# Layer norms of the routed layers: more of the scaling on ScalarE, kept rows written straight to their array, padding zeroed by a DMA

### What is the reference?

```python
x = x + 0.5 * moe(_layernorm(x), ...)          # norm 0, routed layer: top 2 of 8 experts, capacity 1024
x = x + mamba(_layernorm(x), ...)              # norm 1, state space layer
x = x + 0.5 * moe(_layernorm(x), ...)          # norm 2, the same routed layer again
x = x + 0.5 * soft_moe(_layernorm(x), ...)     # norm 3, soft mixture of 64 experts
x = x + gated_linear_attention(_layernorm(x), ...)
x = x + 0.5 * soft_moe(_layernorm(x), ...)

def _layernorm(x, axis=-1, eps=1e-05):
    m = jnp.mean(x, axis=axis, keepdims=True)
    v = jnp.var(x, axis=axis, keepdims=True)
    return (x - m) / jnp.sqrt(v + eps)
```

### What was edited?

The diff, cut to its core. `KEPT` is (0, 2, 3), `PER_CHUNK` 4, `CHUNKS` 8, `LOW` 121. In norms 0 and 2 DVE scales chunk 0 and ACT the chunks 1 to 7, as X times rstd plus a bias of minus mean times rstd, which DVE makes (`ln_shift`). In norms 1 and 3 DVE scales the first tile of each chunk and ACT the other three. Kept rows go to XN without the copy. In norms 1 and 3 ACT copies out a chunk's transposes one chunk later than before.

```diff
             experts(0, 0)
+            sp_.wait_ge(sem("y_sum"), 6)
+            pad = dts[LOW - 96:P, :, :].rearrange("p b (k w) -> p (b k) w", w=P)
+            sp_.dma_start(pad, zero[LOW - 96:P, 0:P].unsqueeze(1).to_broadcast([P - LOW + 96, TILES, P])).then_inc(sem("ones"), 16)
             sp_.wait_ge(sem("gated"), CHUNKS)
...
-            pool.wait_ge(sem("y_sum"), CHUNKS)
-            pool.memset(dts[:, :, :], 0.0).then_inc(sem("ones"), 1)
...
+            def ln_apply(n, c):
+
+                whole = n in (0, 2)
+                hold(act, sem("ln_shift"), shifted(n, c))
+                if n == 1 and c >= 2:
+                    act.wait_ge(sem("ln_T"), 8 * n + c - 1)
+                for j in range(0 if whole else 1, PER_CHUNK):
+                    t = PER_CHUNK * c + j
+                    normed = XN[:, t, 0:D] if n in KEPT else stage[:, c % 2, D * j:D * (j + 1)]
+                    ins = act.activation(normed, X[:, t, :], ACT.Identity, bias=ln_s[:, 0, t:t + 1], scale=ln_s[:, 7, t:t + 1])
+                ins.then_inc(sem("ln_x" if whole else "ln_x_act"), 1)
+
             def ln_copies(n, b, h, bank):
 
                 c = 2 * b + h
-                if n in KEPT:
-                    hold(act, sem("ln_x"), 8 * n + c + 1)
-                    act.activation(XN[:, ds(4 * c, 4), 0:D], stage[:, h, :].rearrange("p (j d) -> p j d", d=D),
-                                   ACT.Copy).then_inc(sem("ln_keep"), 1)
                 hold(act, sem("ln_T"), 8 * n + c + 1)
...
             for c in range(CHUNKS):
                 ln_scale(0, c)
+                if c > 1:
+                    ln_apply(0, c - 1)
                 if c:
                     ln_copies(0, (c - 1) // 2, (c - 1) % 2, 0)
+            ln_apply(0, CHUNKS - 1)
...
-                for c in range(CHUNKS):
-                    ln_scale(n, c)
-                    if c == CHUNKS - 1 and m == 0:
+                for c in range(CHUNKS + 2):
+                    if c < CHUNKS:
+                        ln_scale(n, c)
+                    if 1 <= c <= CHUNKS:
+                        ln_apply(n, c - 1)
+                    if c >= 2:
+                        ln_copies(n, (c - 2) // 2, c % 2, 4)
+                    if m == 0 and c == CHUNKS - 1:
                         copy_u(0, 0, 0, True)
-                    if c:
-                        ln_copies(n, (c - 1) // 2, (c - 1) % 2, 4)
-                if m == 0:
-                    act.wait_ge(sem("prepared"), U_PADDED)
-                    first_taps(0, 0)
-                ln_copies(n, BATCH - 1, 1, 4)
+                    if m == 0 and c == CHUNKS:
+                        act.wait_ge(sem("prepared"), U_PADDED)
+                        first_taps(0, 0)
...
-                for j in range(PER_CHUNK):
-                    ins = dve.tensor_scalar(stage[:, h, D * j:D * (j + 1)], X[:, ds(4 * c + j, 1), :].rearrange("p a d -> p (a d)"),
+                for j in range(1 if n in (1, 3) else PER_CHUNK):
+                    t = 4 * c + j
+                    normed = XN[:, t, 0:D] if n in KEPT else stage[:, h, D * j:D * (j + 1)]
+                    ins = dve.tensor_scalar(normed, X[:, ds(t, 1), :].rearrange("p a d -> p (a d)"),
                                             ln_s[:, 4, at + j:at + j + 1], ln_s[:, 7, at + j:at + j + 1], ALU.subtract, ALU.mult)
                 ins.then_inc(sem("ln_x"), 1)
...
+            def ln_shift(n, c):
+
+                dve.wait_ge(sem("ln_rstd"), 8 * n + c + 1)
+                dve.scalar_tensor_tensor(ln_s[:, 0, 4 * c:4 * (c + 1)], ln_s[:, 4, 4 * c:4 * (c + 1)], -1.0,
+                                         ln_s[:, 7, 4 * c:4 * (c + 1)], ALU.mult, ALU.mult).then_inc(sem("ln_shift"), 1)
+
+            def ln_scaled(n, c):
+                if n in (1, 3) or c:
+                    ln_shift(n, c)
+                if n in (1, 3) or not c:
+                    ln_apply(n, c, c % 2)
...
                 pe.wait_ge(sem("ln_x"), v + 1)
+                if n in (1, 3):
+                    pe.wait_ge(sem("ln_x_act"), CHUNKS * (n // 2) + c + 1)
```

More of the change, by code:

```diff
@@ L316, in done, with shifted @@
             return (fine + 2 * PER_CHUNK) * m + c + 1
+        def shifted(n, c):
+            return {0: 0, 1: 7, 2: 15, 3: 22, 5: 30}[n] + c + (n not in (0, 2))
         def below(i, n):
@@ L521, in experts @@
                     hold(pool, sem("slots"), R * m + r + 1)
-                    hold(pool, sem("ln_keep"), CHUNKS * m + c1)
+                    hold(pool, sem("ln_x"), 16 * m + c1)
                     for t in range(PER_CHUNK * c0, PER_CHUNK * c1):
@@ L794, in low_rank @@
                 if below(v, 1):
-                    act.wait_ge(sem("ones"), 8)
+                    act.wait_ge(sem("ones"), 7 + 16)
                 act.activation(dts[0:LOW - 96, ds(b, 1), CHUNK * h:CHUNK * (h + 1)].rearrange("p a t -> p (a t)"),
@@ L838, in _ @@
                 ln_scale(2, c)
+                if c > 1:
+                    ln_apply(2, c - 1)
                 if c:
                     ln_copies(2, (c - 1) // 2, (c - 1) % 2, 6)
+            ln_apply(2, CHUNKS - 1)
             ln_copies(2, BATCH - 1, 1, 6)
@@ L1047, in ln_place @@
             def ln_place(c):
-                act.wait_ge(sem("ln_shift"), c + 1)
+                act.wait_ge(sem("ln_shift"), shifted(5, c))
                 for t in range(PER_CHUNK * c, PER_CHUNK * (c + 1)):
@@ L1134, in ln_apply @@
                 dve.wait_ge(sem("ln_rstd"), v + 1)
-                if not (isinstance(v, int) and v < 2):
+                if n not in KEPT:
                     dve.wait_ge(sem("ln_T"), v - 1)
-                    if n in KEPT and not (isinstance(c, int) and c < 2):
-                        dve.wait_ge(sem("ln_keep"), 8 * KEPT.index(n) + c - 1)
                 at = 4 * (h if n == 4 else c)
-                for j in range(PER_CHUNK):
-                    ins = dve.tensor_scalar(stage[:, h, D * j:D * (j + 1)], X[:, ds(4 * c + j, 1), :].rearrange("p a d -> p (a d)"),
+                for j in range(1 if n in (1, 3) else PER_CHUNK):
+                    t = 4 * c + j
+                    normed = XN[:, t, 0:D] if n in KEPT else stage[:, h, D * j:D * (j + 1)]
+                    ins = dve.tensor_scalar(normed, X[:, ds(t, 1), :].rearrange("p a d -> p (a d)"),
                                             ln_s[:, 4, at + j:at + j + 1], ln_s[:, 7, at + j:at + j + 1], ALU.subtract, ALU.mult)
                 ins.then_inc(sem("ln_x"), 1)
+            def ln_shift(n, c):
[7 more added lines that the diff above has]
+                    ln_apply(n, c, c % 2)
             incl, loc, _ = run
@@ L1218, in _ @@
                 if c:
-                    ln_apply(0, c - 1, (c - 1) % 2)
+                    ln_scaled(0, c - 1)
                 if c in CHOOSE:
                     choose(0, CHOOSE[c])
-            ln_apply(0, CHUNKS - 1, 1)
+            ln_scaled(0, CHUNKS - 1)
             route_rest(0)
@@ L1325, in experts @@
                     if grp:
-                        ln_apply(2 * m + 1, grp - 1, (grp - 1) % 2)
-                ln_apply(2 * m + 1, CHUNKS - 1, 1)
+                        ln_scaled(2 * m + 1, grp - 1)
+                ln_scaled(2 * m + 1, CHUNKS - 1)
                 if m == 1:
@@ L1426, in _ @@
                 if c:
-                    ln_apply(2, c - 1, (c - 1) % 2)
+                    ln_scaled(2, c - 1)
                 if c in CHOOSE:
                     choose(1, CHOOSE[c])
-            ln_apply(2, CHUNKS - 1, 1)
+            ln_scaled(2, CHUNKS - 1)
             route_rest(1)
@@ L1594, in attended @@
                 ln_statistics(5, c)
[L1596 to L1599, removed]
             silu_kq(0, 0)
@@ L1606, in _ @@
                 if b >= 2:
-                    ln_shift(2 * b - 4)
-                    ln_shift(2 * b - 3)
+                    ln_shift(5, 2 * b - 4)
+                    ln_shift(5, 2 * b - 3)
                 scan(n + 1)
@@ L1626, in _ @@
                     attended(2 * b - 1)
-            ln_shift(4)
-            ln_shift(5)
+            ln_shift(5, 4)
+            ln_shift(5, 5)
             gated(3)
@@ L1634, in last_batch @@
                 for h in range(HALVES):
-                    ln_shift(6 + h)
+                    ln_shift(5, 6 + h)
             soft(1, 5, last_batch)
@@ L1650, in ln_turn @@
                 for j in range(PER_CHUNK):
-                    ins = pe.transpose(pbank(bank)[:, P * j:P * (j + 1)], stage[:, h, P * j:P * (j + 1)], ident[:, :])
+                    normed = XN[:, 4 * c + j, 0:D] if n in KEPT else stage[:, h, P * j:P * (j + 1)]
+                    ins = pe.transpose(pbank(bank)[:, P * j:P * (j + 1)], normed, ident[:, :])
                 ins.then_inc(sem("ln_T"), 1)
```

### Where does the old version spend its time?

One profiled execution on the slowest core, in us unless ns is written; L12 is line 12 of the kernel. 1 busy time (PEld: TensorE's weight loads), 2 busy tenths in 40 slices (PEclk: granted clock), 3 DMA queues, 4 the chain that ended last, 5 costly groups with the idle time before them and its releaser, 6 DMA issues.

```text
span 2223.5 us, 24267 instructions
## 1 busy us (share of the span) xinstructions
PE 1869.2 (84%) x6046; PEld 907.2 (41%) x6046; DVE 1664.2 (75%) x2148; ACT 1181.7 (53%) x2820; POOL 1231.5 (55%) x796
## 2 busy tenths in 40 slices
PE   4099686888888825987999899998987999999998
PEld 3067532333333513764333344443343433344443
DVE  7033588999999831328999858885797999958886
ACT  2322286555555341217999754432456999953332
POOL 4635209999999574544999700000885999900000
PEclk9999898999999957989999999998899999999999
DMA  8123384545544122334000000000740300000000
GB/s 269 56 83 101 109 138 133 173 176 175 175 171 172 62 70 63 98 131 102 0 0 0 1 1 1 0 0 19 190 138 19 80 0 0 0 1 5 10 9 15
DMA packets 102319, 163.62 MB, mean 74 GB/s; under 512 B 11008, under 2 KB 65843, under 8 KB 102113
## 3 DMA queue, kind: packets, MB, share of 16 engines
q1 hardware_dynamic: 94050, 146.41, 22.2%
q0 software_dynamic: 8192, 16.30, 2.1%
HBM read 125.09 MB, written 38.14 MB: 73 GB/s over the span
## 4 chain that ended last, share of the span: by engine, by line
PE 40%; DVE 25%; issue 14%; POOL 14%; ACT 3%; DMA 3%; POOLq 1%; DVEq 0%; SPq 0%; ACTq 0%
PE ps L1990 10%; PE ps L1722 5%; PE ps L1735 5%; DVE arena L1508 5%; PE ps L1936 4%; POOL slot_inputs L526 4%; PE ps L1861 3%; PE ps L1927 3%; DVE arena L1446 3%; DVE arena L1452 3%; PE ps L2018 3%; DVE arena L1444 3%; POOL arena L600 2%; POOL arena L575 2%; DVE arena L1391 2%
## 5 line engine op out<-in xcount | busy, mean ns | idle before, releaser
L1936 PE MATMUL ps<-arena 128*128 128x512 f32 x512 | 250.8, 613 | 15.6 <-POOL arena L600 15.5
L608 POOL TENSOR_TENSOR arena<-arena 128x864 f32<-128x864 f32 x128 | 210.1, 1642 | 83.5 <-DVE arena L1444 80.0
L1927 PE MATMUL ps<-c_phiT,arena 128*128 128x512 f32 x512 | 244.8, 602 | 5.4 <-ACT arena L855 2.6
L1990 PE MATMUL ps<-XT,c_phiT 128*128 (+1 forms) x512 | 244.5, 595 | 3.9 <-DVE arena L1484 3.9
L600 POOL TENSOR_TENSOR arena<-arena 128x1024 f32<-128x1024 f32 x128 | 246.6, 1928 | 0.0
L2018 PE MATMUL ps<-arena 128*128 128x512 f32 x512 | 226.3, 601 | 10.7 <-DVE arena L1514 10.7
L638 POOL TENSOR_TENSOR arena<-arena 128x1024 f32<-128x1024 f32 x32 | 63.7, 1999 | 296.5 <-DMA arena<-value_rows 296.3
L538 POOL DMA_INDIRECT token_outputs<-arena x128 | 124.3, 971 | 144.8 <-DVE arena L1283 110.7
L890 ACT ACTIVATE arena<-arena 128x32 f32<-128x32 f32 x640 | 195.7, 311 | 0.0
L1391 DVE TENSOR_TENSOR_SCAN arena<-ps,arena 128x1024 f32<-128x1024 f32 x84 | 188.0, 2275 | 6.4 <-POOL arena L570 6.2
L1861 PE MATMUL ps<-arena,c_ident 128*128 128x512 f32 x336 | 161.0, 601 | 28.4 <-POOL arena L575 28.4
(11 more groups left out here) (234 smaller groups left out, 3704.5 us busy)
## 6 DMA issues: line engine op xcount, KB each, us to landing
arena<-input_gates SPq DMA_DIRECT2D x128, 512.0 KB, 3.8
arena<-value_rows SPq DMA_DIRECT2D x32, 512.0 KB, 4.9
arena<-slot_inputs SPq DMA_DIRECT2D x32, 258.0 KB, 2.9
arena<-in_L_ffn_w SPq DMA_DIRECT2D x32, 256.0 KB, 3.7
arena<-token_outputs SPq DMA_DIRECT2D x16, 512.0 KB, 6.4
slot_inputs<-arena SPq DMA_DIRECT2D x1, 4128.0 KB, 13.4
slot_inputs<-zero SPq DMA_DIRECT2D x1, 4128.0 KB, 36.2
token_outputs<-arena SPq DMA_DIRECT2D x1, 4096.0 KB, 17.9
```

The costliest lines, as they stand in the source:

```text
L608: pool.tensor_tensor(Ed[:, r, PSLOT * NA:].rearrange("p (n q) -> p n q", q=PSLOT), Lc[:, r, PSLOT * NA:].rearrange("p (n q) -> p n q", q=P ...
L1927: ins = pe.matmul(pbank(2 * h + c), xts[:, r // 2, :], phiT[:, at:at + CHUNK], start=True, stop=True)
L1936: ins = pe.matmul(pbank(4 + 2 * h + c), xns[:, r // 2, :], Dd[:, r, CHUNK * c:CHUNK * (c + 1)], start=start, stop=stop, skip_group_check=True)
L1990: ins = pe.matmul(pbank(t % 4), phiT[:, P * t:P * (t + 1)], xt(b, c), start=True, stop=without_m)
```

### How long did it take before?

| What | Value |
| --- | --- |
| median of 3 runs | 2227.64 us (2226.15 to 2227.87) |
| profiled execution, its own time | 2226.84 us |
| span of the profile | 2223.5 us |
| PE busy | 1869.2 us (84%) |
| DVE busy | 1664.2 us (75%) |
| POOL busy | 1231.5 us (55%) |
| ACT busy | 1181.7 us (53%) |
| norms 0, 1, 2, 3 run at about | 20 to 40, 247 to 277, 752 to 790, 997 to 1023 us |

### What was expected?

The norms, bound by DVE before, were to be bound by a loop through three engines. Norm 3 plus 2.4, norm 1 plus 0.5, norm 2 minus 1.2, norm 0 minus 0.2: plus 1.5 us, 2229 us, range 2222 to 2235.

### What happened to the run time?

New time over old: 1.034, so slower.

| | before | after |
| --- | --- | --- |
| median of 8 runs, us | 2227.36 (2225.67 to 2228.57) | 2302.61 (2301.73 to 2304.95) |
| span of the profile, us | 2223.5 | 2300.9 |
| VectorE (DVE) busy, us | 1664.2 | 1639.9 |
| ScalarE (ACT) busy, us | 1181.7 | 1205.8 |

The ratio is 1.034, 95% interval 1.0329 to 1.0352: the change costs 75 us. DVE lost 24 us of busy time and ACT gained 24 us, as meant. Neither explains 75 us.

What follows compares the result with a forecast made beforehand.

Steps and rivals of the forecast that it cites:

- the padding DMA "has some 20 us before ACT needs it": Before ACT's first use of the zeroed rows: the transfer fits in some 20 us; if late, longer by microseconds.
- a loop through DVE, ACT and PE: Norms 1 and 3: this loop becomes the bound, 6.4 us for two chunks, 3.2 per chunk, where DVE took 2.9.
- Norm 3: The loop, the longer tail and the chain of waits through the last copy to XT: plus 2.4 us.
- three turns of the loop: In norm 3, they lose about 1.4 us.
- the longer tail: End of norm 3, where ACT has two more pieces in its queue: 1 us lost.
- Norm 1: Loses the same 2.4 us as norm 3, but the memset on POOL goes: plus 0.5 us after both.
- The memset: In norm 1 it stretched DVE's last scalings and add by 3.3 us, partly hidden by ACT's copies and taps.
- Norms 0 and 2: DVE reaches the second group's routing 2.7 us sooner, ACT takes back 1.5: norm 2 minus 1.2 us, norm 0 minus 0.2.
- The way to the other side: ACT's tiles overlap waits, loop under 2.9 us per chunk, memset's 3.3 us back whole: 2222 us; faster by over 0.2%, chance 0.2.

### Why the prediction missed

The prediction was 2229 us, 2222 to 2235 us, and no change by more than 0.2% as the likeliest. The measured time is 2302.61 us.

**The step that failed: the padding DMA "has some 20 us before ACT needs it".** The prediction took it that the transfer would fit, and priced a late one at "microseconds". It had 25 us (264.22 to 289.19), but it took 92.8 us, and ACT stood 67.85 us for it while the other engines ran out of work. That is the main cause of the slowdown. With this DMA put into the kernel before in place of the memset, and the norms as they were, the kernel took 2293.17 us (one execution), 67.0 us more. With the changed norms, but the memset back and no DMA, it took 2234.64 us.

Why it took so long: it writes the 103 partitions from 25 to 127, and 103 is prime. During the stall DMA moved 19 GB/s at a share of 0.08 of its 16 engines, close to one engine's sixteenth. Over 118 partitions, 2 times 59, the same DMA moved 38 GB/s at a share of 0.15 and took 53.7 us, and the kernel 2263.88 us (one execution). Over 112, 16 times 7, it took 10.1 us and the kernel 2234.09 us. The one with the fewest bytes, over 103 partitions, was the slowest, so neither bytes nor pieces set the time. Whether the number of partitions sets it or the first row (25, 10 and 16 in these three) is left open by the runs. The Trainium skill, DMA: Bandwidth & Descriptors, section Why a DMA increments its semaphore by 16 and not by 1, states that a transfer uses the largest number of engines up to 16 that divides the slowest dimension of both sides, and names 127 partitions as a case that comes out at one. By that rule these are 1, 2 and 16 engines, and the traces agree for the first two with 19 and 38 GB/s; the third's 10.1 us is a ninth of 92.8, not a fifteenth (7 rows for 103). The clears of the kernel before, which read all 128 partitions of the zeroes, would have priced the DMA far too low: the larger one was 4.2 MB in 36.2 us, which makes 14 us of 1.7 MB. A row of another partition count is no price for this one.

**Norms 1 and 3: the mechanism held, the loop was sized too small.** The prediction put the bound from DVE to a loop through DVE, ACT and PE at 6.4 us for two chunks. It is 6.81 us. The piece that the sum left out is a wait of PE in the trace after: the transposes of a chunk (1084.13) wait for the copy of the chunk before to XT (1083.41, 0.57 us), which frees their one PSUM bank, and ACT makes that copy only after it has scaled the next chunk. From the start of the copy to the transposes it adds 0.72 us, of which other terms gave back 0.3. Norm 3 cost 4.2 us, where 2.4 were forecast: 2.2 before the last add, where the prediction put three turns of the loop, two chunks each, at 1.4 (its own 3.2 against 2.9 us a chunk makes 1.8), and 1.9 in the longer tail after it, put at 1. Norm 1 cost 1.2 us from the load of the expert outputs to ACT's first gate copy (38.4 to 39.6 us), where 0.5 was forecast.

**The memset: its price was near, its place was not.** The prediction took the 3.3 us by which the memset held up DVE as partly hidden beside the old norms and credited the change with 1.9 us of it (a loss of 2.4 turned into 0.5). On the old norms it was worth having: with the 112 row DMA in its place the kernel before took 2224.16 against 2227.64 us. On the changed norms it was worth nothing: 2234.64 us with the memset, 2234.09 us with the 112 row DMA. DVE waited 3.78 us for ACT right after it and 4.41 us in the kernel without it, and went on at 278.43 and 278.49 us: the slower schedule had swallowed it. The Trainium skill, SBUF — State Buffer, section SBUF: two separate sides, states that GpSimd and DVE instructions of some forms take one port pair in turn, each for its whole length. The trace of the kernel before agrees in size: beside a memset of 3.55 us four scalings grew by 3.3 us, from 1.08 to 4.36.

**Norms 0 and 2: the gain was not there.** The forecast was minus 1.4 us for both. In norm 2 the second group's first put came 0.2 us earlier, not 1.2, since DVE now stands for the logits. Over both routed layers it waited 24.0 us for them, against 8.5 before. The last put came 1.3 us later, counted from the first output product (103.4 against 102.0 us).

In all, the changed norms came to plus 8 us (ratio 1.0039, 1.0023 to 1.0055) where the sum had 1.5 with the memset's gain in it: the sum was too low, but 2234.64 us is still inside the range that was given. In the traces norm 3 has 4.2 us of it, norm 2 1.3, norm 1 1.2 and norm 0 0.4. The rest, some 1 us, falls between norms 0 and 1, where two executions with the same old norms also differ by 1.3 us (239.97 and 241.28 us at the load of the expert outputs). The DMA's 67 us are what left the range.

The way to the other side that was named, 2222 us by tiles on ACT that overlap the waits, did not come about: three tiles took 1.25 us, 1.2 were counted.

### What carries over to other kernels?

Before a DMA replaces a memset, look at the number of partitions that it writes. Where rows beside the wanted ones may be overwritten, round it up to a multiple of 16: here 112 in place of 103, from row 16 on, made 10.1 us out of 92.8. A stall in which all engines are idle and DMA shows a share near one sixteenth is a sign of it. And when work moves to an engine with time to spare, follow the loop that a chunk goes through, with the copy that frees its PSUM bank: DVE lost 24 us of busy time, and each chunk of norm 3 took 3.4 us instead of 2.9.

### What did the hardware show that was not expected?

- A DMA of 3296 pieces of 512 bytes, SBUF to SBUF, took 92.8 us at a DMA share of one engine, 28 ns a piece or 18 GB/s (1,687,552 bytes in 92.8 us).
- A slow transfer also held the queue that issued it. SyncE's next transfer, a clear over all partitions, was held 80.22 us in the issuing queue, where the same one took 0.58 us in the kernel before. With 118 partitions it was held 42.08 us, with 112 it was not (0.60 us).
- The granted clock of PE fell to a mean of 0.58 between 289 and 320 us and 0.50 between 320 and 357 us, where PE had 3.00 and 0.00 us of work. 0.50 is the lower of its two levels, 1.2 GHz. From 357 to 380 us it was back at a mean of 0.88. That cost little: the copy of ACT that had waited started 68.3 us later than in the kernel with 112 partitions (357.04 against 288.75), and the whole kernel was 68.5 us longer.
